# Token weights split into six transfers on one queue, bias, class and norm rows moved between the patches, and the first layer norm taken tile by tile

## What was changed

The token weights come in six transfers, each just ahead of the patches of its chunk and counted on the same semaphore. The bias, class and norm rows are issued by SyncE between the fourth and the fifth chunk, no longer by ScalarE. SyncE no longer waits for the projection and the norm rows before it issues the loads of the first two layers' weights. TensorE takes chunks 0 to 3 as before, chunk by chunk, then waits for both of the last two and takes them tile by tile, so that a tile is finished with every second product. VectorE adds, takes statistics, aggregates and multiplies the first factor tile by tile. The warming products shrink from 11 groups of eight to 6 ahead of the embedding, and from 11 to 7 behind it.

```diff
--- before.py
+++ after.py
@@ -34,7 +34,7 @@
 BLOCKS = [(0, BLK), (BLK, T - BLK)]
 XT_BLOCKS = [(0, BLK), (BLK, TP - BLK)]
 WIDE = T - BLK
-WARM = (11, 1, 7, 11)
+WARM = (7, 1, 7, 6)
 LN_EPS = 1e-5
 FEATURE_EPS = 1e-4
 GW = FC * D
@@ -328,7 +328,7 @@
 
 
         patch_in = [sem(f"patch_in{i}") for i in range(KT)]
-        tok_in = sem("tok_in"); clspos_in = sem("clspos_in"); rows_in = sem("rows_in")
+        clspos_in = sem("clspos_in"); rows_in = sem("rows_in")
         proj_in = sem("proj_in"); router_in = sem("router_in"); b2_in = sem("b2_in")
         w_in = [sem(f"w_in{i}") for i in range(RING)]; a1_in = sem("a1_in"); a1bn_in = sem("a1bn_in")
         ones_ready = sem("ones_ready"); patch_rows = sem("patch_rows"); const = sem("const"); zeroed = sem("zeroed"); zero_stored = sem("zero_stored")
@@ -380,6 +380,9 @@
             def settle(self):
                 self.eng.wait_ge(self.steps, self.n)
 
+            def after(self, n):
+                self.eng.wait_ge(self.steps, n)
+
         def count_of_rounds(eng, r):
             eng.wait_ge(rounds_ready, r + 1)
             return eng.value_load(rounds[0:1, r:r + 1], min_val=0, max_val=ROUNDS[r] - 1)
@@ -400,8 +403,13 @@
 
         @block.sync
         def _(sp):
-            sp.dma_start(tokw_sb[:, :, :], tok_w).then_inc(tok_in, 16)
             for kt in range(KT):
+                if kt == KT - 2:
+                    sp.dma_start(tokb_sb[:, :], tok_b.partition_broadcast(TT)).then_inc(clspos_in, 16)
+                    sp.dma_start(clspos_sb[:, :], cls_pos).then_inc(clspos_in, 16)
+                    sp.dma_start(row_sb[:, :, :].rearrange("p a d -> p (a d)"),
+                                 rows.rearrange("a d -> (a d)").partition_broadcast(TT)).then_inc(rows_in, 16)
+                sp.dma_start(tokw_sb[:, kt, :], tok_w[:, kt, :]).then_inc(patch_in[kt], 16)
                 sp.dma_start(patch_sb[:, kt, :], patches[:, kt, :]).then_inc(patch_in[kt], 16)
 
             def weights(n):
@@ -427,8 +435,6 @@
                              rows_[0:parts, :, 0:q * width].to_broadcast([parts, n // q, q * width]))\
                   .then_inc(zero_stored, 16)
 
-            sp.wait_ge(proj_in, 16)
-            sp.wait_ge(rows_in, 16)
             load(0)
             load(1)
             sp.dma_start(a_main[:, :], a1_main).then_inc(a1_in, 16)
@@ -644,14 +650,21 @@
 
             pe.wait_ge(ones_ready, 1)
             keep_warm(WARM[3], 0, ones_b, TT)
-            pe.wait_ge(tok_in, 16)
-            for kt in range(KT):
-                pe.wait_ge(patch_in[kt], 16)
-                for t in range(NT):
+
+            def embed(t, kts):
+                for kt in kts:
                     last = mm(PS[0:TT, 3 + t, 0:D], patch_sb[:, kt, cols(t)], tokw_sb[:, kt, :], start=kt == 0,
                               stop=kt == KT - 1)
-                    if kt == KT - 1:
-                        last.then_inc(embedded, 1)
+                return last
+
+            for kt in range(KT - 2):
+                pe.wait_ge(patch_in[kt], 32)
+                for t in range(NT):
+                    embed(t, (kt,))
+            for kt in (KT - 2, KT - 1):
+                pe.wait_ge(patch_in[kt], 32)
+            for t in range(NT):
+                embed(t, (KT - 2, KT - 1)).then_inc(embedded, 1)
             pe.wait_ge(const, 1)
 
             tiled = [False]
@@ -1187,11 +1200,7 @@
         @block.scalar
         def _(act):
             s = nc.scalar
-            act.dma_start(tokb_sb[:, :], tok_b.partition_broadcast(TT)).then_inc(clspos_in, 16)
-            act.dma_start(clspos_sb[:, :], cls_pos).then_inc(clspos_in, 16)
             act.dma_start(proj_sb[:, :], proj).then_inc(proj_in, 16)
-            act.dma_start(row_sb[:, :, :].rearrange("p a d -> p (a d)"),
-                          rows.rearrange("a d -> (a d)").partition_broadcast(TT)).then_inc(rows_in, 16)
             act.dma_start(rw[:, :, :], router_w[0:D0]).then_inc(router_in, 16)
             act.dma_start(rwr[:, :, :], router_w[D0:D]).then_inc(router_in, 16)
             act.dma_start(rb[:, :], router_b.partition_broadcast(TT)).then_inc(router_in, 16)
@@ -1453,23 +1462,36 @@
             dve.wait_ge(clspos_in, 32)
             c.link(v.scalar_tensor_tensor(out=clspos_sb[:, :], in0=tokb_sb[:, :], scalar=is_patch[:, 0:1],
                                           in1=clspos_sb[:, :], op0=ALU.mult, op1=ALU.add))
+            averaged = []
+
+            def first_factor(t):
+                c.after(averaged[t])
+                c.mark(v.scalar_tensor_tensor(out=xn[:, t, :], in0=h[:, t, :], scalar=mv[:, t, 0:1],
+                                              in1=row_sb[:, 0, :], op0=ALU.subtract, op1=ALU.mult))
+
             for t in range(NT):
                 dve.wait_ge(embedded, t + 1)
                 c.mark(v.tensor_tensor(h[:, t, :], PS[0:TT, 3 + t, 0:D], clspos_sb[:, :], ALU.add))
-            c.settle()
-            for t in range(NT):
+                added = c.n
+                if t:
+                    c.after(counted)
+                    c.mark(v.bn_aggr(mv[:, t - 1, :], stats[:, t - 1, :]))
+                    averaged.append(c.n)
+                c.after(added)
                 c.mark(v.bn_stats(stats[:, t, :], h[:, t, :]))
-            c.settle()
-            for t in range(NT):
-                c.mark(v.bn_aggr(mv[:, t, :], stats[:, t, :]))
+                counted = c.n
+                if t == 1:
+                    dve.wait_ge(rows_in, 16)
+                if t:
+                    first_factor(t - 1)
+            c.after(counted)
+            c.mark(v.bn_aggr(mv[:, NT - 1, :], stats[:, NT - 1, :]))
+            averaged.append(c.n)
             c.settle()
             v.tensor_scalar(veps2[:, 0, :], mv[:, :, 1], LN_EPS, None, ALU.add)
             v.tensor_scalar(veps2[:, 1, :], mv[:, :, 1], 1.0 + LN_EPS, LN_EPS * LN_EPS, ALU.mult,
                             ALU.add).then_inc(var_ready, 1)
-            dve.wait_ge(rows_in, 16)
-            for t in range(NT):
-                c.mark(v.scalar_tensor_tensor(out=xn[:, t, :], in0=h[:, t, :], scalar=mv[:, t, 0:1],
-                                              in1=row_sb[:, 0, :], op0=ALU.subtract, op1=ALU.mult))
+            first_factor(NT - 1)
             dve.wait_ge(std_ready, 1)
             v.reciprocal(rstd2[:, :, :], std2[:, :, :]).then_inc(first_rstd, 1)
             dve.wait_ge(first_rstd, 1)
```

## What the kernel has to compute

```python
patches = _patchify(x)                              # 32 images, 16 patches, 768 values
h = jnp.einsum('bnd,de->bne', patches, W) + b + pos_emb[None]
h = jnp.concatenate([jnp.broadcast_to(cls_tok, (32, 1, 192)), h], axis=1)
n = _layernorm(h, axis=-1)                          # of the block
n = _layernorm(n, ln1_g, ln1_b)                     # of the attention, the two are merged in the kernel
```

## Baseline

| | |
|---|---|
| median of three runs | 337.26 us (336.48 to 337.36) |
| profiled execution: its time, and its span | 337.58 us, 335.7 us |
| TensorE (PE) busy | 312.1 us, 93% of the span |
| VectorE (DVE) busy | 130.9 us, 39% |
| ScalarE (ACT) busy | 91.2 us, 27% |
| GpSimd (POOL) busy | 71.7 us, 21% |
| mean granted clock of TensorE | 0.973 |
| the chain that ended last: PE, DVE, ACT | 74%, 8%, 1% |

### One profiled run, no edit

The page is one execution under the profiler, slowest core; times in us unless marked ns, Lnnn a source line. Parts: engine busy times, 40 slices in busy tenths (PEclk is TensorE's granted clock), DMA queues, the critical chain, the costliest instruction groups (busy, mean ns, idle before and its releaser), DMA issues.

```text
span 335.7 us, 6441 instructions
## 1 busy us (share of the span) xinstructions
PE 312.1 (93%) x2661; PEld 261.0 (78%) x2661; DVE 130.9 (39%) x396; ACT 91.2 (27%) x202; POOL 71.7 (21%) x97
## 2 busy tenths in 40 slices
PE   8999898889989999999999999999975999899992
PEld 8896667758977698898899988688644668789992
DVE  0077367790655203126212201358775643221220
ACT  1004543255151201122122222221242552033330
POOL 7608700000005700002400000760000005103333
PEclk9999999999997999999999999999997679999999
DMA  7599999941141245056666441423000001378711
GB/s 212 163 363 381 394 424 421 404 163 43 28 185 33 64 124 213 23 205 226 227 227 226 158 153 40 167 55 137 8 2 0 0 2 34 92 251 273 276 19 9
DMA packets 15266, 53.91 MB, mean 161 GB/s; under 512 B 3284, under 2 KB 8248, under 8 KB 12678
## 3 DMA queue, kind: packets, MB, share of 16 engines
q1 hardware_dynamic: 11488, 49.39, 40.4%
q0 software_dynamic: 2752, 2.48, 3.4%
q10 hardware_dynamic: 998, 1.64, 1.7%
HBM read 38.08 MB, written 15.83 MB: 161 GB/s over the span
## 4 chain that ended last, share of the span: by engine, by line
PE 74%; DVE 8%; POOL 2%; issue 2%; DMA 1%; ACT 1%; POOLq 0%; DVEq 0%
PE PS L827 19%; PE PS L829 18%; PE PS L861 13%; PE PS L634 6%; PE PS L969 4%; PE PS L973 2%; PE PS L749 2%; PE PS L1083 1%; POOL xd L586 1%; PE PS L735 1%; DVE am L1528 1%; PE PS L738 1%; PE PS L1087 1%; PE PS L768 1%; DMA xd<-xn,slot 1%
## 5 line engine op out<-in xcount | busy, mean ns | idle before, releaser
L861 PE MATMUL PS<-ring,hid 128*119 128x192 f32 (+2 forms) x336 | 57.9, 329 | 0.0
L861 PEld LDWEIGHTS PS<-ring,hid 128*119 128x119 f32 (+2 forms) x336 | 53.1, 179 | 3.2 <-issue 1.2
L1590 DVE SCALAR_TENSOR_TENSOR hid<-PS,act_out 128x480 f32<-128x480 f32 (+2 forms) x34 | 20.1, 590 | 70.7 <-ACT act_out L1260 70.7
L586 POOL DMA_INDIRECT xd<-xn,slot x15 | 16.8, 1123 | 122.1 <-DVE slot L1670 118.1
L1260 ACT ACTIVATE act_out<-PS 128x480 f32<-128x480 f32 (+2 forms) x34 | 17.6, 519 | 74.5 <-PE PS L829 74.3
L827 PE MATMUL PS<-xg,ring 128*128 128x160 f32 (+2 forms) x288 | 35.7, 293 | 1.4 <-DVE xg L1684 1.4
L827 PE MATMUL PS<-xt,ring 128*128 128x238 f32 (+3 forms) x144 | 35.4, 427 | 0.9 <-ACT xt L1205 0.9
L1268 ACT ACTIVATE hid<-PS,ring 128x128 f32<-128x128 f32 (+2 forms) x72 | 23.5, 412 | 41.6 <-PE PS L829 41.6
L827 PEld LDWEIGHTS PS<-xg,ring 128*128 128x128 f32 (+1 forms) x288 | 32.5, 190 | 2.1 <-DVE xg L1684 2.1
L829 PE MATMUL PS<-xt,ring 64*128 64x238 f32 (+3 forms) x144 | 33.5, 449 | 0.0
L829 PE MATMUL PS<-xg,ring 64*128 64x160 f32 (+2 forms) x288 | 30.6, 304 | 0.0
(11 more groups left out here) (224 smaller groups left out, 406.1 us busy)
## 6 DMA issues: line engine op xcount, KB each, us to landing
ring<-in_sw SPq DMA_DIRECT2D x10, 1728.0 KB, 7.2
ring<-in_ge SPq DMA_DIRECT2D x10, 1155.0 KB, 6.0
xd<-empty_rows SPq DMA_DIRECT2D x1, 4410.0 KB, 45.3
xd<-zero_rows SPq DMA_DIRECT2D x1, 3840.0 KB, 25.8
yd<-zero_rows SPq DMA_DIRECT2D x1, 3840.0 KB, 34.3
patch_sb<-in_patches SPq DMA_DIRECT2D x6, 297.5 KB, 10.5
xe<-xd SPq DMA_DIRECT2D x8, 120.0 KB, 2.5
yd<-ysb SPq DMA_DIRECT2D x8, 120.0 KB, 1.8
```

What stands on the lines that cost most here:

```text
L586: g.indirect_dma_start(out=xd[r][:, :], out_offset=places(r, j, t), in_=xn_all[0:rows_of(t), t, 0:WIDTH[r]], in_offset=None).then_inc(disp ...
L861: last = mm(out_ap, hid[:, hb, i, at:at + n], w[:, base + i * D:base + (i + 1) * D], start=start and i == 0, stop=i == FC - 1, skip_group_ ...
L1590: v.scalar_tensor_tensor(out=hid[:, u.index % 2, c_:c_ + u.chunks, 0:width], in0=chunk2(PS[:, UPB[pair], 0:u.chunks * width], width), scal ...
```

## A guess before measuring

Bound up to the first transposes by patch transfers, embedding products and VectorE's norm. First tile 2.2 us earlier, waits perhaps 0.4 us, second factors 1.8 us earlier, the rest moving equally: 335.5 us, range 334.2 to 337.2.

## On the chip

The edit cost 1.1% of the run time.

The changed kernel takes 340.5 us, the median of six runs (338.7 to 341.87), against 336.38 us of the kernel before beside it (six runs): a ratio of 1.011, 95% interval 1.0078 to 1.0142. It is slower by 1.1%; 335.5 was forecast. The profiled execution took 340.79 us with a span of 339.0, and a mean granted clock of 0.963 instead of 0.973.

The account below looks back on a forecast made before the run.

Parts of the forecast that it names:

- a chain of transfers, products and norm sets the start: Up to the first transposes, patch transfers, the embedding's products and VectorE's norm bound the kernel; all that follows moves equally, 1.8 us earlier.
- the last chunk would land at 15.4 us, where the input ended: Patch transfers: the last chunk lands at about 15.4 us, so the first tile comes at about 16.2 instead of 18.45.
- the change moves no bytes away: Input transfers: no bytes are moved away, so the last chunk was let land where input ends now, about 15.4 us.
- the rows cost as much ahead of the chunks as beside them: Input transfers: rows issued ahead of the last chunk cost as much as beside it; landing kept at about 15.4 us.
- chunks 0 to 3 would be done by about 14 us: Embedding on TensorE: weights come with their chunk, chunks 0 to 3 finish by about 14 us, leaving two at 0.69 us a tile.
- the order by tiles gains on VectorE: VectorE's norm: work unchanged at about 1 us a tile, waits perhaps 0.4 us more; second factors at about 22.2, 1.8 us earlier.
- The named way to a slower kernel, a fallen clock: TensorE's clock falls, last chunks take 1.37 us a tile, warming products twice as long: 4 us lost, 341 us; slower 0.11.
- fewer warming products ahead let the clock fall: TensorE before the last two chunks: fewer warming products and a wait lower the clock, 4 us lost; chance of slower 0.11.
- the earlier weight loads are off the path: Layer weight loads issued earlier by SyncE: claimed to be off the path, with no time given.

## Looking back

### Why the prediction was wrong

The main cause of the slowdown: the bias and norm rows, broadcast to 119 partitions, are carried by seven of the sixteen transfer engines, and with the change's transfers these seven brought in their part of the last patch chunk only at 16.20 to 18.77 us, the other nine by 13.80. TensorE idled 5.94 us, and its clock fell to the lower level for the chunks that VectorE waits for. With these rows broadcast to 128 partitions, so that sixteen engines carry them, and everything else of the change kept, the kernel took 334.81 us, 0.994 [0.9908, 0.9972] of the kernel before, where the change itself took 340.5, 1.011 [1.0078, 1.0142]. The start of the norm's second factors, the products on VectorE that release the transposes, moved from 27.05 to 21.36 us, 5.69 us, and the median fell by as much, from 340.5 to 334.81.

- **That a chain of transfers, products and norm sets the start** was right. The second factors came 3.03 us later (24.02 to 27.05) and the span grew by 3.3; when they came 2.66 us earlier (21.36) the kernel became faster.
- **That the last chunk would land at 15.4 us, where the input ended** is the step that failed, on two counts. First, 15.4 was read from the row of GB/s, which has a small tail behind it: already before the change the last patch packet ended at 16.40 us and the chunk's semaphore was full at 16.90. Second, "the change moves no bytes away" was taken to mean that the landing stays. The bytes are indeed the same, but the landing moved to 18.77 us, and the packets for these bytes took longer in all (183.6 us against 159.3, below). TensorE saw the last chunk at 18.91, 3.5 us later than forecast. The words that the rows cost as much ahead of the chunks as beside them are not what failed: with the rows given back to the other queue alone, the last chunk was complete at 19.16 and the kernel took 339.74 us. The profile before already showed the bottleneck, and the prediction named it without pricing it: engines 0.45 busy from 11 to 15 us, close to seven of sixteen (it read 44% from 10 to 15 us; over that stretch it is 0.50).
- **That chunks 0 to 3 would be done by about 14 us, since a chunk's weights come with it,** was right: they were done at 12.97. With the landing so late this only made the wait longer.
- **That the order by tiles gains on VectorE** was right. With the change's order on TensorE and VectorE alone, and the transfers as before, the second factors started at 23.31, 0.71 us earlier, and the kernel took 336.45 us (ratio 0.9982 [0.996, 1.0004], no clear difference). From the first tile to the second factors it is 5.57 us at the upper clock, as before; 6.0 were forecast. The gain is well under the 1.8 us forecast for the whole change, since the last chunk is seen at 16.75 there, not at 15.4.
- **The named way to a slower kernel, a fallen clock, 341 us at a chance of 0.11,** is what happened in part, and that its time fits is partly luck. The granted clock was 0.53 from 17 to 24 us in the changed kernel and 1.00 with the rows over sixteen engines, where TensorE waited only 2.10 us. It priced the clock alone at 4 us; in the changed kernel the clock cost 1.58: the first tile took 1.71 us from the chunk's arrival instead of 0.99, and the chain from there 6.43 us instead of 5.57. The 56 warming products behind ran at the upper clock again (3.29 us), not twice as long. The rest of the loss is the late chunk, which this rival did not name. Its chance was too low because the wait in front of the last chunks was taken to be short: by the forecast's own times 1.4 us (14 to 15.4), against 5.94.
- **The account**, against the kernel before: order by tiles -0.71 us, last chunk seen later +2.16 (16.75 to 18.91), lower clock +1.58; the sum is 3.03, the measured shift. The terms are differences along the same timelines, so that they must add up; that the +1.58 is the clock's is read from the longer products. The 0.3 us of the span beyond it is within the spread of the runs.
- **That fewer warming products ahead let the clock fall,** the first half of the named way, is at most a part of it: with eleven groups of warming products ahead again the kernel took 338.95 us (1.0067 [1.0031, 1.0103]), the idle was 3.43 us and the clock still fell; with the rows over sixteen engines and the warming as short as in the change, the idle was 2.10 us and the clock stayed up.
- **That the earlier weight loads are off the path** was neither shown nor refuted. With them held back the kernel took 338.95 us (1.0065 [1.0035, 1.0094]) and the last chunk was seen at 18.05; but with the weights early and only eleven warming groups put back it was seen at 18.22, so that 18.05 lies within what one execution differs from another.

With the rows over sixteen engines the forecast's own numbers nearly come out: last chunk 14.81 us (15.4 forecast), first tile 15.80 (16.2), second factors 21.36 (22.2), 334.81 us (335.5). So the landing is the one term that was far off.

How the 2.16 us by which the last chunk came later divide between the rows' place in the queue, the smaller pieces of the token weights and the early layer weights stays open. With the rows given back to the other queue alone the last chunk was complete at 19.16, so their place alone isn't it. The packets tell in what form the time was lost. The 119 packets of the norm rows took 21.9 us of engine time in all before and 29.0 in the changed kernel, 1.0 us more for each of the seven engines, and those of all input 159.3 and 183.6 us, for the same bytes. With the rows over sixteen engines, the pieces and the early weights kept, it was 155.7 us, and the chunk was seen at 14.81: neither the pieces nor the early weights make it late without rows on seven engines ahead of it or beside it. With the rows behind the chunks, still on seven engines, it was complete at 12.07.

### What to carry to other kernels

Before a transfer is put ahead of another in a queue, look at how many transfer engines carry it: a plateau of the DMA busy share well under one (0.45 here) with a consumer waiting can be a transfer on few engines, and the increments of its semaphore tell how many. What shared those engines landed late with it here. A broadcast over 119 partitions was worth padding to 128, although nobody reads the rest; for other numbers with no large divisor up to sixteen it is worth a try. When a landing time enters a sum, take it from the wait that it ended or from its semaphore, not from where most bytes stop moving. And a later landing on TensorE was paid twice here, since the idle also lowered its clock (2.16 and 1.58 us).

### What the runs showed of the hardware

Packets took longer while seven engines carried the broadcast rows and the other nine were busy with something else, and not when the nine were idle or sixteen engines carried the rows (median ns of one packet, by its bytes, worked out from the packet records of the traces; "held" is the changed kernel with the layer weights issued behind the last chunk, "sixteen" the one with the rows over sixteen engines):

```
                        rows 3840 B   patches 2380 B   layer weights 9240 B   busy share
changed, 12.5-15 us     259           180              606                    1.03
before, 12.5-15 us      155           96               none under way         0.45
held, 10.5-12.5 us      246           127              none under way         1.04
held, 12.5-15 us        160           148              none under way         0.52
sixteen, 10.5-12.5 us   149           98               none under way         1.05
sixteen, 12.5-15 us     none          102              351                    1.02
```

So it is not the layer weights in particular: with them held back the rows' packets took 246 ns while the nine engines still had chunks and pieces to load, and 160 from 12.5 us on, as these ran out. Over the whole input (token weights, patches, bias, class and norm rows), the time by which the last chunk was complete goes with the sum of its packets' times:

```
                              packets of the input, us in all   last chunk complete, us
rows over sixteen             155.7                             14.68
order by tiles alone          158.0                             16.62
before                        159.3                             16.90
layer weights held back       177.4                             17.92
eleven warming groups         181.1                             18.08
changed                       183.6                             18.77
rows on the other queue       205.4                             19.16
```

Two things stand beside this table: over sixteen engines the chunk also comes earlier because the work is spread evenly, and with the rows behind the chunks (167.3 us, chunk complete at 12.07) they are no longer in front of it. Why packets take longer in this mix, no run here settles.

The lower clock lasted very differently. In the changed kernel, where it fell during 5.94 us of idle and TensorE then ran the last two chunks, the granted clock was 0.53 from 17 to 24 us and 1.00 from 24 to 30. With the rows behind the chunks it fell during 4.60 us of idle, ahead of the transposes and the short products of the random features, and was 0.50 from 24 to 60 us, though TensorE was busy for 29.62 of the 30 us from 30 to 60; that execution took 350.59 us. What makes the difference stays open.
